# Idle products in the hand-over, block-diagonal weights, and an earlier first gelu in a one-core vision tower

## The edit

- The idle products: `keep_busy` issues TensorE products of constant operands into a bank whose content nothing reads then, 51 in all of 512 columns each, at thirteen points of the hand-over's program.
- Block-diagonal weights: the value weights of the token stage, of the attention, and the output projection are laid twice on the diagonal of a 128-row tile, so that four products of 128 rows replace eight of 64. x is loaded once in two halves instead of twice whole.
- In the last heads the sums are inverted two tiles earlier, the third batch's loads of the inverses come behind the store of the row maxima, and the exp of the first routing gap comes one tile earlier.
- The first unit's up product is issued within the last head, and its gelu right behind the last exp; one step of the second routing moves behind the first scaled tile.

```diff
             def load_x(b):
-                cols = slice(T * b, T * (b + 1))
-                load_twice(x_rows[:, cols], x_t[:, cols], x_loaded[b])
+                for j in range(2):
+                    first = T * b + HALF * j
+                    sp.dma_start(x_rows[D * j:D * (j + 1), HALF * b:HALF * (b + 1)], x_t[:, first:first + HALF]
+                                 ).then_inc(x_loaded[b], 16)
...
                     if last and u == 1:
-                        for b in range(B - 1):
+                        for b in range(B - 2):
                             load_inverse(b)
...
                             load_values(it * RING + (u - 1 + RING), (u - 1) % RING)
+                        if last and u == 1:
+                            load_inverse(B - 2)
...
                         v_pad[:, :, NT // 2 * j:NT // 2 * (j + 1), 0:DH].rearrange("p h m c -> p m h c"),
-                        ps[:, 5 + j, 0:HALF // 2].rearrange("p (m h c) -> p m h c", h=NH, c=DH), ACT.Copy)
+                        ps[:, 5, :].rearrange("p (m j h c) -> p j m h c", j=2, h=NH, c=DH)[:, j], ACT.Copy)
                 last.then_inc(v_pad_ready, 1)
...
             act.wait_ge(folded, 1)
+            act.wait_ge(zeros_ready, 1)
             A.activation(w_fold[:, :], ps[:, 3, 0:P + 2 * DC + 1], ACT.Copy).then_inc(folded_copied, 1)
+            for j in range(2):
+                rows = slice(D * j, D * (j + 1))
+                A.activation(wvo_d[rows, DC * j:DC * (j + 1)], ps[rows, 3, P:P + DC], ACT.Copy).then_inc(wvo_ready, 1)
             leave_k(0)
...
                     A.activation(proj_bb[:, :], ps[:, 7, 2 * P:2 * P + D], ACT.Copy).then_inc(bias_kept, 1)
+                    act.wait_ge(pads_ready, 1)
+                    for j in range(2):
+                        rows = slice(D * j, D * (j + 1))
+                        A.activation(qkv_vd[rows, rows], qkv_w[rows, 2 * D:3 * D], ACT.Copy).then_inc(vd_ready, 1)
+                        A.activation(proj_d[rows, rows], proj_s[rows, :], ACT.Copy).then_inc(proj_d_ready, 1)
                     act.wait_ge(up_loaded, 16)
-                    act.wait_ge(pads_ready, 1)
                     for j in range(2):
...
                             output_copy(it, g, u)
-                        if last and (u, s) == (RING - 1, NT - 2):
+                        if last and (u, s) == (RING - 1, NT - 3):
                             act.wait_ge(gap_ready, 1)
...
                 attend_act(it, False, False)
-            attend_act(G // RING - 1, False, True)
-            output_copy(G // RING, G, 0)
             def gelu(k):
...
+            attend_act(G // RING - 1, False, True)
+            act.wait_ge(pv_done[0], G * (NT // 4) + 1)
+            gelu(0)
+            output_copy(G // RING, G, 0)
             WITHIN = {E - 1: (weights_copy, 1), E + 1: (leave_ye, 0), E + 4: (norm_copy, B - 1),
...
                       3 * E + 1: (leave_ye, 2)}
-            act.wait_ge(pv_done[0], G * (NT // 4) + 1)
-            for k in range(UNITS):
+            for k in range(1, UNITS):
                 if k == 1:
...
                                         ((u + 1) % 2, it * (2 * N_MAX_ROWS) + (u + 1) // 2 * N_MAX_ROWS))
-                        if last and (u, s) == (0, 5):
+                        if last and (u, s) == (0, 3):
                             for b in range(B - 1):
...
                                (logits_bias, 2), (two_weights, 0), (all_weights, 0), (route_parts, 0),
-                               (weights_copy, 0), (first_choice, 1), (second_top, 1)):
+                               (weights_copy, 0), (first_choice, 1)):
                 stage(arg)
...
                     pe.wait_ge(k_copied, b + 1)
+                else:
+                    pe.wait_ge(wvo_ready, 2)
                 for c in range(NT // 2):
-                    for j in range(2):
-                        last = mm(ps[:, v_bank(b) + j, DC * c:DC * (c + 1)], x_half(b, j)[:, P * c:P * (c + 1)],
-                                  wvo[D * j:D * (j + 1), :], start=True, stop=True)
+                    first = 2 * DC * (c % 2)
+                    last = mm(ps[:, v_bank(b) + c // 2, first:first + 2 * DC], x_rows[:, HALF * b + P * c:HALF * b + P * (c + 1)],
+                              wvo_d[:, :], start=True, stop=True)
                 last.then_inc(v_projected, 1)
...
                 pe.wait_ge(qk_r_ready, n + 1)
+                if n == 0:
+                    pe.wait_ge(vd_ready, 2)
                 for c in range(NT // 2):
-                    for j in range(2):
-                        rows = slice(D * j, D * (j + 1))
-                        last = mm(ps[:, 5 + j, D * c:D * (c + 1)], hn_t[rows, P * c:P * (c + 1)], qkv_w[rows, 2 * D:3 * D],
-                                  start=True, stop=True)
+                    last = mm(ps[:, 5, P * c:P * (c + 1)], hn_t[:, P * c:P * (c + 1)], qkv_vd[:, :], start=True, stop=True)
                 last.then_inc(vv_done, 1)
...
+            def keep_busy(times):
+                for _ in range(times):
+                    mm(ps[:, 4, :], flip_b[:, :], k_ring[:, 0, 0:HALF], start=True, stop=True)
             first_scores(1, 2)
...
             project_qk(B - 2)
-            first_scores(2, 4)
+            keep_busy(8)
+            first_scores(2, 3)
+            keep_busy(6)
+            first_scores(3, 4)
+            keep_busy(5)
             project_vv(B - 2)
             first_scores(4, 5)
+            keep_busy(2)
             turn_hn(B - 1)
+            keep_busy(3)
             project_qk(B - 1)
             first_scores(5, 7)
+            keep_busy(6)
             project_vv(B - 1)
-            first_scores(7, 2 * NT)
+            for i in range(7, 2 * NT):
+                first_scores(i, i + 1)
+                keep_busy(3 if i < 2 * NT - 2 else 0)
             pe.wait_ge(qk_r_ready, B)
...
                 if b == 0:
+                    pe.wait_ge(proj_d_ready, 2)
                     for i in range(2):
                         pe.wait_ge(s1_reduced[i], G * NT // 2)
-                if 0 < b < B - 1:
-                    pe.wait_ge(res_seq, b)
+                if b == 2:
+                    pe.wait_ge(res_seq, 1)
                 if b == B - 1:
                     pe.wait_ge(w_t_copied, B - 1)
-                if b < B - 1:
-                    for c in range(NT // 2):
-                        for j in range(2):
-                            rows = slice(D * j, D * (j + 1))
-                            last = mm(ps[:, 2 + j, D * c:D * (c + 1)], ao_all[rows, b, P * c:P * (c + 1)],
-                                      proj_s[rows, :], start=True, stop=True)
-                else:
-                    for j in range(2):
-                        for c in range(NT // 2):
-                            rows, m = slice(D * j, D * (j + 1)), NT // 2 * j + c
-                            last = mm(ps[:, 7, D * m:D * (m + 1)], ao_all[rows, b, P * c:P * (c + 1)],
-                                      proj_s[rows, :], start=True, stop=True)
-                        if j == 0:
-                            last.then_inc(proj_half, 1)
-                            pe.wait_ge(proj_half, 1)
+                for c in range(NT // 2):
+                    last = mm(ps[:, proj_bank(b), P * c:P * (c + 1)], ao_all[:, b, P * c:P * (c + 1)], proj_d[:, :],
+                              start=True, stop=True)
                 last.then_inc(proj_done, 1)
...
+            def up(k):
...
             WITHIN = {(2, 1): [(project_attention, 0)], (2, 2): [(project_attention, 1)],
                       (2, 4): [(project_attention, 2)], (2, 6): [(turn_norm, 0)], (3, 0): [(logits, 0)],
-                      (3, 1): [(turn_norm, 1)], (3, 2): [(logits, 1)], (3, 3): [(turn_norm, 2)], (3, 4): [(logits, 2)]}
+                      (3, 1): [(turn_norm, 1)], (3, 2): [(logits, 1)], (3, 3): [(turn_norm, 2)], (3, 4): [(logits, 2)], (3, 6): [(up, 0)]}
```

More of the change, by code:

```diff
@@ L67, in vit_tower_kernel @@
         gamma_sb = sb("gamma_sb", [P, NT, T], fp32)
-        x_rows = sb("x_rows", [P, N_ALL], fp32)
+        x_rows = sb("x_rows", [P, B * HALF], fp32)
         tok_w = sb("tok_w", [P, tok_pack.shape[1]], fp32)
@@ L79, in vit_tower_kernel @@
                                                               (P + 2 * DC, P + 2 * DC + 1)))
+        wvo_d = sb("wvo_d", [P, 2 * DC], fp32)
+        qkv_vd = sb("qkv_vd", [P, P], fp32)
+        proj_d = sb("proj_d", [P, P], fp32)
         bv_b = sb("bv_b", [D, 2, P], fp32)
@@ L154, in vit_tower_kernel @@
         inverse = sb("inverse", [P, B, D], fp32)
-        inv_all = x_rows[:, 0:B * HALF].rearrange("p (b q) -> p b q", b=B)
+        inv_all = x_rows[:, :].rearrange("p (b q) -> p b q", b=B)
         ao_all = sb("ao_all", [P, B, HALF], fp32)
@@ L197, in vit_tower_kernel @@
         warm_ready = sem("warm_ready")
+        zeros_ready = sem("zeros_ready")
+        wvo_ready = sem("wvo_ready")
+        vd_ready = sem("vd_ready")
+        proj_d_ready = sem("proj_d_ready")
```

(49 more changed lines are left out.)

8 lines of the change are left out of this document (2 added, 6 removed).

## The program it belongs to

```python
h = tok(x)                                   # x: 4 batches, 1024 tokens, 64 features
h = h + attn(layernorm(h))
h = h + ffn(layernorm(h))

def tok(x):
    q, k, v = x @ Wq + bq, x @ Wk + bk, x @ Wv + bv
    y = ((d_gamma * (q @ k.T)) @ v) @ Wo + bo
    return where(y >= 0, y, prelu_a * y)

def attn(x):                                 # 8 heads of 8 features, 1024 tokens
    qkv = x @ qkv_w + qkv_b
    p = softmax(q * scale @ k.T + bias[h, n - m])
    return (p @ v) @ proj_w + proj_b

def ffn(x):                                  # 8 experts, the two with the largest logits
    xn = (x - mu) * rsqrt(var + eps) * gamma + beta
    w = softmax over the top 2 of (xn @ Wr + br), 0 elsewhere
    return sum_e w[:, e] * (gelu(xn @ W1[e] + b1[e]) @ W2[e] + b2[e])
```

## The kernel as it stood

| what | value |
|---|---|
| time, median of 3 runs | 559.15 us (555.03 to 562.77) |
| profiled execution's own time | 554.93 us |
| its span | 553.1 us |
| TensorE busy | 518.5 us, 94% |
| VectorE busy | 456.8 us, 83% |
| ScalarE busy | 354.1 us, 64% |
| mean granted clock of TensorE | 0.968 |
| token stage, hand-over, heads, units | to 97, to 126, to 461, to 553 us |

### One profiled run, no edit

The page is one execution under the profiler, slowest core; times in us unless marked ns, Lnnn a source line. Parts: engine busy times, 40 slices in busy tenths (PEclk is TensorE's granted clock), DMA queues, the critical chain, the costliest instruction groups (busy, mean ns, idle before and its releaser), DMA issues.

```text
span 553.1 us, 12957 instructions
## 1 busy us (share of the span) xinstructions
PE 518.5 (94%) x4238; PEld 177.2 (32%) x4238; DVE 456.8 (83%) x538; ACT 354.1 (64%) x625; POOL 86.5 (16%) x182
## 2 busy tenths in 40 slices
PE   7999999569999999999999999999999888999996
PEld 6233333322333333333333333333333343233221
DVE  2668779877999999999999999999999686766644
ACT  2011222325898888888988988989888665445442
POOL 9601011324100100101001001010010452111000
PEclk9999999756999999999999999999999899999999
DMA  7910359580332322322223223222244101000000
GB/s 256 251 34 2 84 177 241 153 265 24 86 81 60 91 80 64 85 74 82 78 62 88 79 62 85 75 77 80 65 118 115 31 9 33 23 15 6 20 19 19
DMA packets 51095, 46.33 MB, mean 84 GB/s; under 512 B 26265, under 2 KB 39034, under 8 KB 51066
## 3 DMA queue, kind: packets, MB, share of 16 engines
q1 hardware_dynamic: 51066, 45.94, 29.8%
HBM read 29.75 MB, written 16.17 MB: 83 GB/s over the span
## 4 chain that ended last, share of the span: by engine, by line
PE 68%; DVE 4%; DMA 2%; issue 1%; SPq 1%; ACT 1%; POOL 0%; DVEq 0%; ACTq 0%; POOLq 0%
PE ps L1415 25%; PE ps L1325 13%; PE ps L1400 13%; PE ps L1548 5%; PE ps L1574 5%; PE ps L1339 1%; PE ps L1404 1%; DVE probs L1157 1%; PE ps L1561 1%; DMA q_ring<-maxima 1%; PE ps L1465 1%; DMA maxima<-max_t 1%; SPq L408 1%; DVE nmax L880 1%; PE ps L1571 1%
## 5 line engine op out<-in xcount | busy, mean ns | idle before, releaser
L880 DVE TENSOR_REDUCE nmax<-ps 128x1 f32<-128x1024 f32 x256 | 302.0, 1219 | 19.9 <-PE ps L1325 11.3
L735 ACT ACTIVATE probs<-ps 128x512 f32<-128x512 f32 x512 | 278.3, 597 | 54.4 <-PE ps L1400 44.6
L1415 PE MATMUL ps<-probs,v_ring 128*32 128x256 f32 x2048 | 165.4, 396 | 0.0
L1325 PE MATMUL ps<-k_ring,q_ring 48*128 48x512 bf16 x512 | 103.8, 402 | 6.3 <-DVE nmax L880 6.2
L1400 PE MATMUL ps<-q_ring,k_ring 51*128 51x512 bf16 x512 | 101.9, 387 | 5.5 <-DMA q_ring<-maxima 1.5
L1325 PEld LDWEIGHTS ps<-k_ring,q_ring 48*128 48x128 bf16 x512 | 25.2, 95 | 113.7 <-issue 100.7
L1415 PEld LDWEIGHTS ps<-probs,v_ring 128*32 128x32 f32 x2048 | 40.6, 108 | 63.1 <-issue 36.2
L1157 DVE TENSOR_TENSOR probs<-probs,ps 128x1024 f32<-128x1024 f32 x32 | 39.0, 1220 | 25.4 <-PE ps L1561 20.1
L754 ACT ACTIVATE probs<-ps,wide_w 128x1024 f32<-128x1024 f32 x32 | 35.3, 1114 | 35.0 <-PE ps L1548 33.2
L901 DVE SCALAR_TENSOR_TENSOR gated<-ps,v_s,gamma_sb 128x1024 f32<-128x1024 f32 x32 | 40.8, 1281 | 13.0 <-PE ps L1247 12.6
L588 POOL TENSOR_TENSOR max_p<-nmax,zeros 128x8 bf16<-128x8 f32 x32 | 6.5, 202 | 270.2 <-DVE nmax L880 260.7
(11 more groups left out here) (163 smaller groups left out, 325.3 us busy)
## 6 DMA issues: line engine op xcount, KB each, us to landing
k_ring<-qk_parts SPq DMA_DIRECT2D x64, 96.0 KB, 2.4
q_ring<-qk_parts SPq DMA_DIRECT2D x64, 96.0 KB, 2.4
gamma_sb<-gamma_t SPq DMA_DIRECT2D x4, 1024.0 KB, 11.1
v_padded<-v_pad SPq DMA_DIRECT2D x4, 1024.0 KB, 6.1
v_ring<-v_padded SPq DMA_DIRECT2D x32, 128.0 KB, 3.2
outputs<-o_t SPq DMA_DIRECT2D x32, 128.0 KB
qk_parts<-qk_h SPq DMA_DIRECT2D x8, 384.0 KB, 4.3
x_ring<-bias_parts SPq DMA_DIRECT2D x32, 96.0 KB, 3.1
```

What stands on the lines that cost most here:

```text
L735: A.activation(probs[:, s % 4, HALF * j:HALF * (j + 1)], ps[:, key_bank(s, j), :], ACT.Exp).then_inc(exp_done[j], 1)
L880: V.tensor_reduce(nmax[:, par, s:s + 1], ps[:, bank:bank + 2, :].rearrange("p a n -> p (a n)"), AX, ALU.max, negate=True).then_inc(s1_redu ...
L1325: return mm(ps[:, bank + j, :], q_ring[rows, u, P * s:P * (s + 1)], k_ring[rows, u, HALF * j:HALF * (j + 1)], start=True, stop=(s > 0 or j ...
L1415: last = mm(ps[VC * j:VC * (j + 1), PVB, 0:2 * P], v_ring[:, u, m, :], probs[:, m % 4, 2 * P * j:2 * P * (j + 1)], start=(m == 0), stop=(m ...
```

## On the chip

The kernel now needs 1.0% less time.

The changed kernel takes 551.86 us (median of 22 runs, 549.45 to 560.3) against 556.88 us for the kernel before (22 runs beside them, 554.55 to 563.61). The ratio is 0.9897 (95% interval 0.9874 to 0.992): about 5.7 us faster, inside the range but half of the 11.5 us forecast, and within 2% of the kernel before, while the forecast gave the larger chance, 0.55, to more. The ratio leaves out the executions that lie over 1.5% above the fastest of their kernel, at a lower mean clock (0.976 in three of the changed kernel's, of 558.16 to 560.3 us, against 0.989 or more in the others), and so differs a little from that of the medians, which lie 5.0 us apart.

What follows compares the result with a forecast made beforehand. TensorE bounds the heads (94% busy); in the hand-over VectorE's row maxima and the wait for rounded maxima set the order. Terms of 3.8, 1.5, 3, 2.2 and 1 us, about 11.5 off 559.15, gave 547.5 us, range 542 to 555.

Steps and rivals of the forecast that it cites:

- the wide weights: Block-diagonal weights halve groups of sixteen records at five further token-stage places and three in the last heads: roughly 3 us.
- the hand-over: Between token stage and heads, full clock and fewer products bring VectorE's qk_h wait forward some 2 us: 1.5 us gained.
- The 51 idle products: If they hold the clock, the 8.8 us stretch from the hand-over into the first head shrinks by about 3.8 us.
- The last heads: In the last head, two inverse loads go behind the maxima store and inversion comes earlier: 1.2 us, perhaps 1 of clock.
- The early gelu: Table load and first gelu leave the path to the first scaled hidden tile, which then waits for routing: 1 us.
- The way to slower that I named: Clock drops anyway; idle products ahead of real ones cost 22 us, perhaps half hidden: 566 us; over 2% slower, chance 0.06.

## Review

### Why half of the forecast gain came

The forecast was 11.5 us in five terms; 5.7 us were measured. The direction was right, and three of the terms came, two of them smaller than forecast; two did not, the wide weights (3 us) and the hand-over (1.5 us), and a loss was left out. That the time still fell inside the stated range, 542 to 555 us, says little: the range reached to within 2 us of the kernel before.

**Main cause of the gain.** Two terms carry it. The 51 idle products let the first head run at full clock: 7.7 us instead of 10.5. Put alone into the kernel before they made it 7.8 us, and the changed kernel without them took 10.0 us, so they give 2.3 to 2.7 us where 3.8 were forecast; at full clock that head waits for row maxima and exps. And the end of the program, cut at the bias products of heads 28 and 31, is 4.4 us shorter in the two profiled executions (39.5 us between these products and 94.6 us behind them before, 37.5 and 92.2 after). The token stage takes back 3.4 us in them (81.1 to 84.5 us), of which 1.6 us are a chance fall of the clock, and so the spans differ by 4.3 us only (553.1 and 548.8).

**The hand-over gave 0.4 us, forecast 1.5 us.** I took VectorE's wait for the leading part of the split q and k (qk_h) as the term that sets it. That wait did shrink, from 3.46 to 1.77 us, but another chain set the end, and by the times of its rows had set it already in the kernel before, though it was moved only in the changed one: GpSimd's queue has the last part of the fourth batch's q and k, held by a store, in front of the split of head 0's maxima, and the load of these maxima stands behind two stores on the sync queue. That load starts 28.4 us into the hand-over before and 27.9 us with the change, where VectorE waited 1.90 us for the split. The hand-over took 31.2 us after 31.6. With those two queues reordered it took 28.7 us, so the time was there to be had.

**The block-diagonal weights gave 3 us in the forecast and about nothing in the products.**
```profile
31.46 1.01 PE L1227 MATMUL ps<-w_fold,x_rows 64*128 64x65 f32 x16
```

```profile
31.37 1.16 PE L1253 MATMUL ps<-wvo_d,x_rows 128*128 128x130 f32 x8
```

The Trainium skill, TensorE: Matmul & The Clock Gate, section "Why this matters for your kernels", says that products with few rows placed on different row groups run concurrently; the trace agrees: in the first of the two rows the two records of a pair, one on each half of the rows, start 0.007 us apart and the pairs follow each other every 0.111 us, and in the second the single records of 128 rows follow every 0.112 us. Over the token stage the wide products cost 0.45 us (61.60 us before from the copy that ends batch 0 to that of batch 3, 62.05 with them). The one place where they help is the fourth batch's output projection, 2.27 to 1.16 us, because there the old code ran the two halves one after the other, with records of 64 rows 0.112 us apart; with that edit alone the stretch from the first scaled hidden tile to the end went from 87.6 to 86.7 us.

**What the forecast left out.** Four small copies that fill those weights stand on ScalarE in front of the copy that ends batch 0. They cost 0.84 us: that copy starts 24.47 us after the first score product where such copies were put into the kernel before, against 23.63 us in a trace of like start without them. With them moved one batch later the changed kernel took 549.3 us, ratio 0.9853 (0.9802 to 0.9903) against 0.9897, intervals that overlap. In the profiled execution the longer wait (2.15 us) was also followed by half clock, 1.6 us more; four other traces with the same copies show none.

**The last heads, forecast 2.2 us** (a shorter queue of loads and an earlier inversion). They are 0.9 us shorter where both sides have 3.4 us at half clock (39.5 us before, 38.6 us with the change and the copies moved); the 2.0 us of the two profiled executions hold a chance difference of the clock besides. How much of the 0.9 us the loads give stays open: with the schedule of the last heads alone put into the kernel before they took 45.1 us, with 18.5 us at half clock, where the old schedule took 44.7 with 20.5. **The early gelu, forecast 1 us:** from the last corner product to the first scaled tile 7.0 us became 5.95; alone it was tried only in a trace with half clock in this stretch (6.79 us).

Without the chance falls of the clock these measured terms come to 2.7 (idle products), 0.4 (hand-over), 0.9 (last heads), 1.05 (gelu) and 1.3 us (first scaled tile to the end), less 0.84 for the copies and 0.7 for the wide products up to head 0's first score (0.25 us behind the last batch's copy included), about 4.8 us by this estimate, near the 5.7 measured.

The way to slower that I named, idle products that hold up real ones, didn't come: the hand-over took 31.1 us without them and 31.2 with them.

With the copies moved and the two queues reordered the kernel took 546.95 us, ratio 0.9802 (0.9748 to 0.9855): about the time that was forecast, but by edits that the forecast did not have. With one wait in the last heads shifted or filled besides it took 546.3 and 546.6 us, no clear step further.

### What to carry to other kernels

Here idle products on TensorE paid in the stage behind the wait, not in the wait: count the first products that then run at full clock, and nothing else. Before counting on a shorter wait, look at what stands in order in front of the next engine's work (here a store-bound operation on GpSimd and two stores on the sync queue), and move that too. Before halving a count of products, compare the time of the whole group: pairs on different halves of the rows may already run side by side, as they did here, and the copies that prepare the wide weights need a place where no one waits behind them.

### What the runs showed of the hardware

The granted clock fell to 0.5 behind short waits in some executions and not in others with the same wait: in the last heads behind 1.30 us in four traces (3.4 to 20.5 us of half clock) and not in two, and, in the kernels with the narrow weights, at 1.56 us in three and not in one. A stretch of 20.5 us, 19.0 of it in these heads, costs 7.2 us there (44.7 against 37.5 us), about as much as one kernel's runs differ. The two levels, 0.5 and 1.00 of 2.4 GHz, are those that the Trainium skill names in TensorE: Matmul & The Clock Gate, section "Part 1: The HAM clock gate"; no other level appears in these traces.

A VectorE and a GpSimd operation on the same kind of tile held each other up, and the one that started second paid. VectorE's scaling of the norm (L897) took 1.52 us where GpSimd's square of another tile (L628) had started 0.07 us ahead of it, and 0.69 us where it started 0.16 us ahead of the square, which then took 1.42 us instead of 1.04, or had no square beside it. The first pair is alike in twelve of the thirteen traces:

```profile
442.66 1.04 POOL L628 TENSOR_TENSOR sq<-xc 128x512 f32<-128x512 f32 x1
442.73 1.52 DVE L897 TENSOR_TENSOR hn<-xc,rstd 128x512 f32<-128x512 f32 x1 [1.16 <-POOL rstd L571]
...
447.25 0.69 DVE L897 TENSOR_TENSOR hn<-xc,rstd 128x512 f32<-128x512 f32 x1
447.41 1.42 POOL L628 TENSOR_TENSOR sq<-xc 128x512 f32<-128x512 f32 x1 [0.64 <-DVE xc L881]
...
451.66 0.69 DVE L897 TENSOR_TENSOR hn<-xc,rstd 128x512 f32<-128x512 f32 x1
```

The scaling of 1.52 us ends at 444.25 us, and the turn behind the 1.30 us wait in the last heads starts at 444.30: 0.83 us of that wait are the time that the square cost. What another order of the two would give was not tried.
